# Weight slices in two buffers, half of the rounding on GpSimd, and other slots for the side steps, in the first attention's second batch

**Profile.** The page is one execution under the profiler, slowest core; times in us unless marked ns, Lnnn a source line. Parts: engine busy times, 40 slices in busy tenths (PEclk is TensorE's granted clock), DMA queues, the critical chain, the costliest instruction groups (busy, mean ns, idle before and its releaser), DMA issues. The chain is left out here.

```text
span 752.9 us, 13056 instructions
## 1 busy us (share of the span) xinstructions
PE 668.7 (89%) x4834; PEld 421.4 (56%) x4834; DVE 579.5 (77%) x1069; ACT 373.2 (50%) x584; POOL 251.5 (33%) x375
## 2 busy tenths in 40 slices
PE   5899999999999989899789899888899898888943
PEld 4456666676667667556566567563454444434431
DVE  3698967976976787596766867729989999899665
ACT  4453343344334334433424335415967998778911
POOL 3286454544454320423210131205523332223200
PEclk9999999999999999999999999998999999999975
DMA  9366779566665559875646676527999999798900
GB/s 301 104 141 134 174 158 180 136 145 133 134 140 130 138 134 215 195 172 122 158 91 136 153 168 129 142 66 196 184 153 153 160 204 195 134 132 160 198 1 7
DMA packets 347151, 111.21 MB, mean 148 GB/s; under 512 B 313544, under 2 KB 344528, under 8 KB 346832
## 3 DMA queue, kind: packets, MB, share of 16 engines
q1 hardware_dynamic: 347088, 110.39, 70.0%
HBM read 32.23 MB, written 0.26 MB: 43 GB/s over the span
## 5 line engine op out<-in xcount | busy, mean ns | idle before, releaser
L851 PE MATMUL psum<-c_nat,eT 128*128 128x256 f16 x1536 | 193.1, 277 | 4.1 <-ACT u_sb L974 4.1
L825 PE MATMUL psum<-cT,qk 128*128 128x512 f16 x768 | 171.0, 379 | 1.7 <-ACT cT L752 1.1
L1567 ACT ACTIVATE cT<-psum,bias,q_scale 128x1024 f16<-128x1024 f32 x128 | 153.5, 1203 | 37.0 <-PE psum L1492 32.2
L851 PEld LDWEIGHTS psum<-c_nat,eT 128*128 128x128 f16 x1536 | 153.0, 100 | 32.8 <-issue 5.4
L1492 PE MATMUL psum<-kT,v_space 128*128 128x512 f16 x512 | 145.6, 393 | 20.7 <-DVE tops L1598 16.3
L1598 DVE TENSOR_REDUCE tops<-psum 128x1 f32<-128x512 f32 x256 | 158.1, 681 | 2.1 <-PE psum L1492 1.8
L825 PEld LDWEIGHTS psum<-cT,qk 128*128 128x128 f16 x768 | 74.8, 98 | 86.9 <-issue 2.0
L1492 PEld LDWEIGHTS psum<-kT,v_space 128*128 128x128 f16 x512 | 45.7, 99 | 93.2 <-DVE tops L1598 62.4
L1007 DVE TENSOR_REDUCE neg_max<-psum 128x1 f32<-128x2048 f32 x32 | 73.2, 2288 | 23.8 <-PE psum L825 23.5
L995 DVE TENSOR_TENSOR e_lo<-e_all,e_hi 128x2048 f16<-128x2048 f32 x32 | 79.8, 2494 | 0.0
L953 ACT ACTIVATE e_all<-psum,neg_max 128x2048 f32<-128x2048 f32 x32 | 63.1, 1972 | 22.3 <-DVE neg_max L1009 22.1
(11 more groups left out here) (227 smaller groups left out, 840.1 us busy)
## 6 DMA issues: line engine op xcount, KB each, us to landing
wq_h<-in_L_xattn_Wq SPq DMA_DIRECT2D x32, 128.0 KB, 2.4
wk_h<-in_wkT SPq DMA_DIRECT2D x32, 128.0 KB, 2.4
wv_h<-in_L_xattn_Wv SPq DMA_DIRECT2D x32, 128.0 KB, 2.4
wo_h<-in_L_xattn_Wo SPq DMA_DIRECT2D x32, 128.0 KB, 2.6
mx_land<-in_mx_weights SPq DMA_DIRECT2D x8, 384.0 KB, 3.6
v_space<-in_ctx SPq DMA_DIRECT2D x4, 512.0 KB, 6.4
cT<-in_ctx SPq DMA_DIRECT2D x2, 1024.0 KB, 10.5
c_nat<-in_expert_wT SPq DMA_DIRECT2D x2, 1024.0 KB, 7.3
```

Source lines behind the costliest of these rows:

```text
L825: ins = pe.matmul(s_ps[:, n * 512:(n + 1) * 512], c.qk[:, u % 2, q_part, k, :], m.cT[:, b, c_part, 4 * n:4 * n + 4, k, :], start=(k, q_par ...
L851: ins = pe.matmul(u_ps, c.eT[:, v % 2, e_part, j, :], m.c_nat[:, v // H0, c_part, j, :], start=(j, e_part, c_part) == (0, 0, 0), stop=(j, ...
L1567: act.activation(x.y[:, u % 2, q * CHUNK:(q + 1) * CHUNK], m.bank(3 + 2 * (q % 2), 2), ACT.Exp, bias=x.bias[:, u:u + 1], scale=m.q_scale[: ...
```

**Timings so far.**

- median of three runs: 755.43 us (754.15 to 756.01)
- the profiled execution: 754.25 us
- its span: 752.9 us
- mean granted TensorE clock: 0.958
- TensorE busy: 668.7 us, 89% of the span
- VectorE busy: 579.5 us, 77%
- ScalarE busy: 373.2 us, 50%
- GpSimd busy: 251.5 us, 33%

**Task.**

```python
x = x + L0_xattn(layernorm(x), ctx)       # 16 heads of 128, softmax over 2048 context rows, per batch
x = x + L0_attn(layernorm(x))             # "mix": W_in, rotary, cosine sums, W_out
x = x + L0_ffn(layernorm(x))              # "experts": 8 experts, the top 2 of each token
x = x + L1_xattn(layernorm(x), ctx)       # 16 heads of 16, over 4096 rows, q, k, v and weights rounded to 8 bits
x = x + L1_attn(layernorm(x))             # dilated attention
x = x + L1_ffn(layernorm(x))              # gate, up and down, weights and inputs in a block format

def _quantize_mx(x, ebits, mfrac, emax_elem, max_norm):      # blocks of 32 along the last axis
    amax = jnp.max(jnp.abs(xb), axis=-1, keepdims=True)
    sexp = jnp.floor(jnp.log2(jnp.where(amax == 0, 1.0, amax))) - emax_elem
    scale = jnp.exp2(sexp)
    return _quantize_elem(xb / scale, ebits, mfrac, max_norm) * scale    # weights: 2, 1.0, 2.0, 6.0
```

**Modification.** The slices land in two buffers, and slice n + 1 is asked for when slice n - 1 is done; the rounded values get a buffer of their own. GpSimd does the add and the subtract that round a slice, and every second of the 16 products that round the values. VectorE's reciprocal of the row sum stands ahead of the slice work. The side steps get other slots. Semaphores of loads that are awaited together are merged, and GpSimd's zeroing of the queries' space comes behind its part of the norm.

```diff
-MIX_AT = dict(norm=(19, 2), again=(19, 3), scaled=(20, 0), plus=(20, 1), xT=(20, 3), qkv0=(21, 0), qkv1=(21, 2),
-              turn=(21, 3), squares=(22, 0), product=(22, 1), unit=(22, 2), a=(23, 0), yT=(23, 2), out=(24, 0))
-EX_AT = dict(norm=(24, 0), apply=(24, 1), xT=(24, 2), gate=(25, 0), gap=(25, 2), coef=(25, 2), prod0=(25, 3),
-             prod1=(26, 1), prod2=(27, 1), prod3=(27, 3), coefT=(28, 0), bias=(28, 1))
-QU_AT = dict(norm=(28, 1), apply=(28, 2), xT=(29, 0), q=(29, 2), both=(29, 3), qT=(30, 1))
+MIX_AT = dict(norm=(19, 2), again=(20, 0), scaled=(20, 2), plus=(20, 3), xT=(21, 0), qkv0=(21, 1), qkv1=(22, 0),
+              turn=(22, 1), squares=(23, 0), product=(23, 1), unit=(23, 1), a=(24, 0), yT=(24, 3), out=(25, 0))
+EX_AT = dict(norm=(25, 0), apply=(25, 2), xT=(26, 0), gate=(26, 1), gap=(26, 2), coef=(26, 3), prod0=(27, 0),
+             prod1=(27, 3), prod2=(28, 2), prod3=(29, 0), coefT=(29, 1), bias=(29, 2))
+QU_AT = dict(norm=(29, 2), apply=(30, 0), xT=(30, 2), q=(31, 0), both=(31, 1), qT=(32, 0))
...
-        self.land = sb("mx_land", [P, MX_SLICE])
+        self.land = [sb(f"mx_land{n}", [P, MX_SLICE]) for n in range(2)]
...
+        self.mx_q = sb("mx_q", [P, MX_SLICE], BF16)
...
-        self.mx_q = flat(self.tmp)[:, 0:MX_SLICE // 2].bitcast(BF16)
...  sp_cross
-            if n < MX_SLICES:
-                sp.dma_start(g.land[:, :], t["mx_weights"][:, n * MX_SLICE:(n + 1) * MX_SLICE]).then_inc(s["mx_in"], 16)
+                sp_load_slice(sp, g, s, t, 0)
+            if n + 1 < MX_SLICES:
+                sp_load_slice(sp, g, s, t, n + 1)
...
-        if u == H0 + 10:
+        if u == H0 + 11:
             sp.wait_ge(s["ex_pe0"], EX_PE["prod3"])
             sp_load_experts(sp, m, s, t, 1)
...
+def sp_load_slice(sp, g, s, t, n):
+    sp.dma_start(g.land[n % 2][:, :], t["mx_weights"][:, n * MX_SLICE:(n + 1) * MX_SLICE]).then_inc(
+        s[f"mx_in{n % 2}"], 16)
...  pool_cross
+        side.upto(4 * u + 2)
+        if H0 + 2 <= u < H0 + 2 + KT // 4:
+            value_round(pool, m, s, 2 * (u - H0 - 2) + 1)
+        if H0 <= u < UNITS and (u - H0) % 2 == 0:
+            pool_slice_round(pool, g, s, (u - H0) // 2)
         side.upto(4 * u + 3)
...  dve_cross
+        if 0 <= v < UNITS:
+            if v > 0:
+                dve.wait_ge(s["u_out"], v)
+            dve.wait_ge(s["exp"], v + 1)
+            dve.reciprocal(c.inv_sum[:, :], c.row_sum[:, v:v + 1]).then_inc(s["inv_sum"], 1)
...
-            dve_slice_round(dve, m, g, s, n)
+            dve_slice_cut(dve, g, s, n)
         side.upto(4 * u + 1)
         if w is not None:
             add_output(w)
-        if 0 <= v < UNITS:
-            if v > 0:
-                dve.wait_ge(s["u_out"], v)
-            dve.wait_ge(s["exp"], v + 1)
-            dve.reciprocal(c.inv_sum[:, :], c.row_sum[:, v:v + 1]).then_inc(s["inv_sum"], 1)
...
-            for n in (2 * (u - H0 - 2), 2 * (u - H0 - 2) + 1):
-                dve_value_round(dve, m, s, n)
+            value_round(dve, m, s, 2 * (u - H0 - 2))
...
+def pool_slice_round(pool, g, s, n):
+    land = g.land[n % 2][:, :]
+    pool.wait_ge(s["mx_steps"], len(MX) * n + MX["units"])
+    pool.tensor_tensor(land, land, g.tmp[:, :], ALU.add).then_inc(s["mx_round"], 1)
+    pool.wait_ge(s["mx_round"], 2 * n + 1)
+    pool.tensor_tensor(land, land, g.tmp[:, :], ALU.subtract).then_inc(s["mx_round"], 1)
+
+
+def dve_slice_cut(dve, g, s, n):
+    blocks = g.land[n % 2].rearrange("p (n m) -> p n m", m=MXB)
+    dve.wait_ge(s["mx_round"], 2 * n + 2)
+    dve.tensor_tensor(blocks, blocks, spread(g.lim[:, 0, :], 2, MXB), ALU.min).then_inc(s["mx_steps"], 1)
+    dve.wait_ge(s["mx_steps"], len(MX) * (n + 1))
+    if n > 0:
+        dve.wait_ge(s["mx_turned"], 16 * n)
+    dve.tensor_tensor(g.mx_q.rearrange("p (n m) -> p n m", m=MXB), blocks, spread(g.lim[:, 1, :], 2, MXB),
+                      ALU.max).then_inc(s["mx_done"], 1)
...
-def dve_value_round(dve, m, s, n):
+def value_round(engine, m, s, n):
+    read = (n - 1) // 2
+    if n < 2:
+        engine.wait_ge(s["v_scale_dve"], V_SCALE_DVE["inverse"])
+    if n > 0:
+        engine.wait_ge(s["v_rounded_dve"], read // 2 + 1)
+    if read > 0:
+        engine.wait_ge(s["v_rounded_pool"], (read + 1) // 2)
     tiles = slice(2 * n, 2 * n + 2)
+    engine.tensor_tensor(m.v_int[:, tiles, :], m.v_raw[:, tiles, :], spread(m.mix["v_inv"], 1, 2), ALU.mult).then_inc(
+        s["v_rounded_pool" if n % 2 else "v_rounded_dve"], 1)
```

More of the change, by code:

```diff
@@ L70 @@
     x_in wqk_in0 wqk_in1 wvo_in0 wvo_in1 wvo_in2 c_in0 c_in1 c_in2 c_in3 late_in0 late_in1 wkv_in bkv_in
-    mx_in mix_in gate_in expert_in0 expert_in1 expert_in2 bias_in wq1_in bq1_in wp1_in wp1_scaled bp1_in sets_in out_written
+    mx_in0 mx_in1 mix_in gate_in expert_in0 expert_in1 expert_in2 wq1_in wp1_in wp1_scaled sets_in out_written
     constants ln_dve ln_pool ln_dve0 ln_dve1 ln_pool0 ln_pool1
@@ L76 @@
     head_out added
-    kv k_biased v_biased v_abs k_steps k_rounded k_pool k_cut k_turned0 k_turned1 mx_steps mx_done mx_turned
-    v_scale_pe v_scale_dve v_rounded iota q_zeros
+    kv k_biased v_biased v_abs k_steps k_rounded k_pool k_cut k_turned0 k_turned1 mx_steps mx_round mx_done mx_turned
+    v_scale_pe v_scale_dve v_rounded_dve v_rounded_pool iota q_zeros
     mix_pe0 mix_act0 mix_dve0 mix_pool0 ex_pe0 ex_act0 ex_dve0 qu_pe0 qu_act0 qu_dve0
@@ L111 @@
 FF_ACT = steps("aT tanh0 tanh1 tanh2 tanh3 mT0 mT1")
-MX = steps("amax power scale top bottom up expo units plus minus cut low")
+MX = steps("amax power scale top bottom up expo units cut")
 BLOCKS = steps("amax clamp over power scaled rounded back")
@@ L577, in sp_cross @@
             sp.dma_start(m.gateT[:, :, :], t["gate_wT"].rearrange("(k p) e -> p k e", p=P)).then_inc(s["gate_in"], 16)
-            sp.dma_start(m.expert_b[:, :], t["L0_ffn_expert_b"]).then_inc(s["bias_in"], 16)
+            sp.dma_start(m.expert_b[:, :], t["L0_ffn_expert_b"]).then_inc(s["gate_in"], 16)
             sp_load_experts(sp, m, s, t, 0)
-        if u == H0 + 10:
+        if u == H0 + 11:
             sp.wait_ge(s["ex_pe0"], EX_PE["prod3"])
@@ L585, in sp_cross @@
             sp.dma_start(m.wq1[:, :, :], t["L1_xattn_Wq"].rearrange("(k p) n -> p k n", p=P)).then_inc(s["wq1_in"], 16)
-            sp.dma_start(m.bq1[:, :], t["L1_xattn_bq"].partition_broadcast(P)).then_inc(s["bq1_in"], 16)
+            sp.dma_start(m.bq1[:, :], t["L1_xattn_bq"].partition_broadcast(P)).then_inc(s["wq1_in"], 16)
 def sp_turn_values(sp, c, s, v):
@@ L631, in pool_turned_values, with pool_cross @@
             s["uT_out"], 1)
-def pool_cross(pool, m, c, d, s, side):
+def pool_cross(pool, m, c, d, g, s, side):
     full = d.k_full.rearrange("p (h d) -> p h d", h=H1)
@@ L1084, in dve_slice_units @@
 def dve_slice_units(dve, g, s, n):
-    base, sem = (len(MX) - 1) * n, s["mx_steps"]
-    blocks = g.land.rearrange("p (n m) -> p n m", m=MXB)
+    base, sem = len(MX) * n, s["mx_steps"]
+    land, lim = g.land[n % 2], g.lim
+    blocks = land.rearrange("p (n m) -> p n m", m=MXB)
     tmp = g.tmp.rearrange("p (n m) -> p n m", m=MXB)
     am = g.amax[:, :]
-    dve.wait_ge(s["mx_in"], 16 * (n + 1))
+    dve.wait_ge(s[f"mx_in{n % 2}"], 16 * (n // 2 + 1))
     if n > 0:
@@ L1097, in dve_slice_units @@
     dve.wait_ge(sem, base + MX["scale"])
-    dve.tensor_scalar(g.lim[:, 0, :], am, 6.0, None, ALU.mult).then_inc(sem, 1)
-    dve.tensor_scalar(g.lim[:, 1, :], am, -6.0, None, ALU.mult).then_inc(sem, 1)
+    dve.tensor_scalar(lim[:, 0, :], am, 6.0, None, ALU.mult).then_inc(sem, 1)
+    dve.tensor_scalar(lim[:, 1, :], am, -6.0, None, ALU.mult).then_inc(sem, 1)
     dve.tensor_scalar(am, am, ROUND / 2.0, None, ALU.mult).then_inc(sem, 1)
-    if n > 0:
-        dve.wait_ge(s["mx_turned"], 16 * n)
-    dve.tensor_scalar(g.tmp[:, :].bitcast(I32), g.land[:, :].bitcast(I32), EXPONENT, None,
+    dve.tensor_scalar(g.tmp[:, :].bitcast(I32), land[:, :].bitcast(I32), EXPONENT, None,
                       ALU.bitwise_and).then_inc(sem, 1)
@@ L1139, in dve_value_scales @@
     dve.tensor_copy(m.mix["v_inv"], ps[:, 0:D]).then_inc(sem, 1)
-def dve_value_round(dve, m, s, n):
[L1144 to L1147, removed]
+def value_round(engine, m, s, n):
[6 more added lines that the diff above has]
+        engine.wait_ge(s["v_rounded_pool"], (read + 1) // 2)
     tiles = slice(2 * n, 2 * n + 2)
-    dve.tensor_tensor(m.v_int[:, tiles, :], m.v_raw[:, tiles, :], spread(m.mix["v_inv"], 1, 2), ALU.mult).then_inc(
-        s["v_rounded"], 1)
+    engine.tensor_tensor(m.v_int[:, tiles, :], m.v_raw[:, tiles, :], spread(m.mix["v_inv"], 1, 2), ALU.mult).then_inc(
+        s["v_rounded_pool" if n % 2 else "v_rounded_dve"], 1)
 def sp_ahead(sp, a, s, t):
@@ L1161, in sp_ahead @@
     sp.dma_start(a.wp1[:, :, :], t["L1_xattn_Wp"].rearrange("(k p) n -> p k n", p=P)).then_inc(s["wp1_in"], 16)
-    sp.dma_start(a.bp1[:, :], t["L1_xattn_bp"].partition_broadcast(P)).then_inc(s["bp1_in"], 16)
```

(26 more changed lines are left out.)

**Outcome.** Run time went down by 2.5%.

The changed kernel takes 736.74 us (median of four, 732.93 to 737.67) beside 755.12 us (754.15 to 756.01) for the kernel before: ratio 0.9747, 95% interval 0.971 to 0.9785, or 18.4 us less.

The account below looks back on a forecast made before the run. TensorE was taken to bound the second batch of the first attention: 755.4 - 11 (stops) - 3 (clock) + 2 (queries) = 743.4 us. It predicted 743.5 us, 735 to 752 eight times in ten, faster by over 0.3% at 0.84.

Parts of the forecast that it names:

- TensorE sets the pace, and only its stops can be won: Second batch of the first attention: TensorE is filled, so VectorE's savings of over 50 us pay only as vanished stops.
- VectorE is late because it stands in its program for a slice to land: At each of eight slices VectorE waits for the landing, 37.6 us in all; two buffers should remove this wait.
- 11 of the 14.0 us in four stops go: TensorE's stops on VectorE's xn, xm, x_res and GpSimd's xm, 262 to 475 us: 11 of 14.0 us were to vanish.
- 3 us of the clock: Behind the longest TensorE stop the granted clock shows 0.89 over 30 us; 3 us were to be won back.
- 2 us back for the queries that end beside the last attends: The moved queries end beside the last attends, with little left to cover them: 2 us were added to the time.
- GpSimd takes the rounding and it fits: GpSimd's rounding, 4.4 us a slice, fits a two-unit turn of about 28 us; VectorE gives up 15.6 us and eight products.
- The way to the other side: GpSimd's passes and later expert loads cost 1 us per 16 units, moved queries 5 us: 762 us; slower given 0.09.

**Why the prediction was right.**

**The cause.** The gain comes from asking for each weight slice two units ahead. With the second landing buffer (and the separate buffer for rounded values) alone, the kernel before went from about 756.2 to 739.5 us (ratio 0.9777); with everything else of the change and only one landing buffer it took 754.7 us (0.9987). Leaving out the loads after the first slice, in the kernel before, gave 740.1 us (0.9768), which puts it on the wait for the landing, and not on the traffic, which the two buffers leave as it was. By the ratios this is nine tenths of the gain (2.2 of 2.5%); the rest comes with the new slots.

**TensorE sets the pace, and only its stops can be won.** Right. The changed stage is 21.9 us shorter; 14.7 us of it is TensorE's idle time and about 6.6 us its clock, and its matmuls are the same in number.

**VectorE is late because it stands in its program for a slice to land.** Right for the most part. That wait was 37.6 us and is 3.9 us, all of it slice 0. Its cost is that of the small VectorE steps behind it, on whose results TensorE stands. The longest stop of the kernel before (5.6 us, on xn) shows it. VectorE's timeline:

```profile
376.47 0.95 DVE L1092 TENSOR_REDUCE mx_amax<-mx_land 128x24 f32<-128x768 f32 x1 [2.27 <-DMA mx_land<-in_mx_weights]
...
379.60 0.41 DVE L451 TENSOR_SCALAR xn<-x_res,moments,rstd 128x256 f32<-128x256 f32 x1
```

Ahead of xn stand 2.3 us of waiting for the landing and 3.1 us of the slice's own work. The stop on GpSimd's xm (3.2 us) has another cause: VectorE's xm stands behind e_lo and a maximum of 2.3 us each. With the buffers alone that stop was 3.5 us, and it took the new slots beside the buffers to bring it to 0.6 us.

**11 of the 14.0 us in four stops go.** About right: 2.8 + 0.6 + 0.2 = 3.6 us are left, so 10.4 us went. What of it is the slots' and what the buffers' was not said ahead; with the buffers alone 7.0 us of these stops were left.

**3 us of the clock.** The mechanism held, the size was off, and this was the first mis-sized term: it measured 6.6 us. I had read one window, 355 to 385 us at 0.89, and put it down to the longest stop; it holds two stretches at 0.50, one behind the stop on VectorE's xm (2.6 us) and one behind that on xn (5.6 us). The stage had five such stretches, each behind a stop of TensorE of 2.0 to 5.6 us, and four of them went. Not every stop brings one: behind the 2.6 us on x_res in the kernel before, and the 2.8 us on xn in the changed one, the clock stayed at full. What makes the difference was not tried.

**2 us back for the queries that end beside the last attends.** Wrong in sign. TensorE's wait for the last units' u_sb fell from 4.1 to 0.7 us, its wait for the queries' own operand is 0.3 us, and the second attention begins 20.4 us earlier (484.9 for 505.3 us). In the kernel before ScalarE's u_sb stood 4.2 us for VectorE's reciprocal; in the changed one, where the reciprocal stands ahead of the slice work, it no longer does. So the clock gave 3.6 us more than the forecast, and this term some 5 us (3.4 us won where 2 us were to be lost); they are why 736.7 us came out and not 743.5 us. The forecast is closer than its terms: the 3.7 us lost outside the stage, within the spread of the runs, hide a part of these errors.

**GpSimd takes the rounding and it fits.** It fits, but it brings nothing, and that was another step that missed: VectorE was to be spared 15.6 us of rounding and eight value products (5.8 us at 0.72 us each), but its busy time fell by only 7.5 us (579.5 to 572.0 us). Its other work became longer: the sixteen e_lo of the stage take 42.7 us for 38.3 us, and the eight products that it kept take 1.0 us each. The two-unit turn was priced at 28 us and is 30 us in the kernel before. With the same buffers and slots and the rounding on VectorE the kernel takes 735.5 us, beside 736.7 us: not told apart. With one landing buffer GpSimd's share costs 6.2 us (754.7 for 748.5 us, on two chips; 1.1% by the ratios). The prediction priced a GpSimd pass over 768 columns at 2.2 us; the two measured 1.86 and 2.33 us. It did not price that VectorE and GpSimd hold each other up.

**The way to the other side.** The fear was that GpSimd's passes and the later expert loads would hold back transposes and values, at 1 us for each of the 16 units. It did not come: TensorE's idle time in the whole stage, for all causes, is 9.7 us in the changed kernel.

**The slots.** They are the second part: put back to the old places in the changed kernel the time is 5.3 us more (742.0 us). New slots, with the earlier reciprocal and the buffer for rounded values, but one landing buffer and VectorE rounding, gave 1.2% (748.5 us). 1.2% and the buffers' 2.2% make 3.4%, and both together, with the rounding on VectorE, measured 2.7%; with an interval of about 0.4% to either side of each, the difference is hardly clear of the noise. That the two gains overlap is likely, since one makes an operand early and the other asks for it late, and it is not shown. What the earlier reciprocal and the separate buffer for the rounded values give by themselves was not tried.

**What to carry to other kernels.**

When an engine runs its program in order, a wait of its own that "costs nothing" (37.6 us on an engine 77% busy) can be paid by whoever stands behind the next small step; look for the load that is asked for only when its buffer is free, and ask one turn earlier. Price a removed TensorE stop with the half-clock stretch behind it where the rows show one, and read it for every stop and not from one window. Before moving work to GpSimd, look whether it lengthens VectorE's operations beside it: here 21 us of work taken off VectorE spared it about half of that and were worth nothing in the time. No run separates whether the longer operations or VectorE's idle time is the reason.

**What the runs showed of the hardware.**

VectorE and GpSimd hold each other up. In the changed kernel VectorE's e_lo takes 2.28 us at the least and 3.90 us at the most; in the kernel before it takes 2.76 us at the most. The slowest lies here; GpSimd's timeline, then VectorE's:

```profile
368.37 1.82 POOL L1121 TENSOR_TENSOR mx_land<-mx_land,mx_tmp 128x768 f32<-128x768 f32 x1 [1.94 <-DVE mx_tmp L1115]
370.27 2.14 POOL L1123 TENSOR_TENSOR mx_land<-mx_land,mx_tmp 128x768 f32<-128x768 f32 x1
372.37 2.71 POOL L648 TENSOR_TENSOR u_parts<-u_sb,u_parts 128x256 f16<-128x256 f32 x1
```

```profile
368.88 1.86 DVE L1166 TENSOR_TENSOR v_space<-v_space,cT 128x512 f16<-128x512 f32 x1
370.66 3.89 DVE L1006 TENSOR_TENSOR e_lo<-e_all,e_hi 128x2048 f16<-128x2048 f32 x1
```

The value product, 0.68 us elsewhere, ends 0.55 us after GpSimd's first pass. e_lo starts 0.4 us into the second pass and ends 2.14 us after that pass, about its own length. GpSimd's u_parts, begun meanwhile, ends 0.5 us after e_lo at 2.71 us. Each time the later one ends about its own length behind the earlier.

The Trainium skill, "SBUF — State Buffer", section "Who interferes with whom", says that the port pair which the two share is an exclusive lock, that a VectorE instruction with two inputs in SBUF contends with a GpSimd instruction that reads SBUF, and, of VectorE's two-port modes, that the first holds the pair for its whole instruction while the other blocks and does not merely slow down. If that holds for e_lo, which has two inputs in SBUF, it would take the rest of the pass and then its own 2.28 us, 1.75 + 2.28 = 4.0 us, and the trace has 3.89 us. "Perfetto Trace Analysis" of the Trainium skill, section "Optimizing Scalar/DVE Operations", warns that moving work between the two might not help; the times with the rounding on VectorE (735.5 us) and shared with GpSimd (736.7 us) agree.
